# Value products and feed-forward products of an attention stage in 64-row tile pairs, begun four steps into a unit

### Which function is being tuned?

```python
xn = layernorm(x)                                   # x: (2, 8192, 1024)
Q, K = rope(xn @ Wq + bq, xn @ Wk + bk); V = xn @ Wv + bv
S = einsum('bhqd,bhkd->bhqk', Q, K)                 # 16 heads of 64
ctx = softmax(causal(S) / 8) @ V
s = ctx @ Wo + bo
h = layernorm(gelu(xn @ ternary(W_fc).T)) ; g = silu(h @ ternary(W_proj).T)
y = x + s * g
```

### What does the change do?

Value products: each of the two products per head is cut into two 64-key halves, which run in two 64-row tiles. A round is one half for head A in one tile and the other half for head B in the other tile; the second round comes a step later and swaps them. In every unit but the first the rounds of its steps k begin at step 4 + k // 2 at the earliest, so that two steps' worth run in each step until they are two steps behind again. `Pb` has 5 buffers. The feed-forward products run as pairs as well: the low 64 rows of block m beside the high 64 rows of block m - 1, in slots that are given out by a new rule. xn5 is reloaded in two halves. The context banks are copied whole (two copies), and halves are shifted between partitions afterwards from SBUF. `zst` has 2 buffers, and the output bias `bob` lies elsewhere and is loaded after the attention.

```diff
@@ buffers
-    zst = [sbB(f"zst{i}", [128, 512]) for i in range(4)]
+    zst = [sbB(f"zst{i}", [128, 512]) for i in range(2)]
-    Pb = [sbB(f"Pb{i}", [128, 1024], BF16) for i in range(3)]
+    Pb = [sbB(f"Pb{i}", [128, 1024], BF16) for i in range(5)]
+    ey = sbB("ey", [128, 512])
@@ order of the work
-    FILL0, FILL1 = 64, 1184
-    def slots(G):
-        k = G - G0[STEPS[G][0]]
-        return 0 if not FILL0 <= G < FILL1 else 10 if k == 2 else 1
-    SLOTS = [slots(G) for G in range(NSTEP)]
-    FILL = [8 * 4 * HCN * sum(SLOTS[:G]) // sum(SLOTS) for G in range(NSTEP + 1)]
+    AV1 = [[] for _ in range(NSTEP + 4)]
+    AV2 = [[] for _ in range(NSTEP + 4)]
+    for G in range(NSTEP):
+        u, k = STEPS[G][0], G - G0[STEPS[G][0]]
+        at = G + 2 if u == 0 else max(G + 2, G0[u] + 4 + k // 2)
+        AV1[at].append(G)
+        AV2[at + 1].append(G)
+    NB = 4 * HCN
+    FILL0 = 40
+    FILL = [0]
+    hold = FILL0
+    for G in range(NSTEP):
+        k, a, n = G - G0[STEPS[G][0]], STEPS[G][4], FILL[-1]
+        if G < hold or 4 <= k < 7 or a >= 2:
+            more = 0
+        elif a == 1 or k >= 7:
+            more = 2 if a == 0 and G % 2 else 1
+        else:
+            more = 2
+        more = min(more, 8 - n % 8, 8 * (NB + 1) - n)
+        FILL.append(n + more)
+        if more and (n + more) % 8 == 0:
+            m = (n + more) // 8
+            hold = G + (7 if m % HCN < 2 and 1 < m < NB else 2)
...
@@ sync_program
         for G in range(NSTEP):
+            if G in RELOAD_AT:
+                tt = RELOAD_AT[G]
+                e.wait_ge(s_fl, HCN * tt)
+                e.dma_start(out=xn5[0:64, :], in_=xn_dram[tt, 0:64, :]).then_inc(q_xl, 16)
...
                 if hc == HCN - 1 and tt + 1 < 4:
                     e.wait_ge(s_f, n + 1)
-                    e.dma_start(out=xn5[:], in_=xn_dram[tt + 1]).then_inc(q_xt, 16)
+                    e.dma_start(out=xn5[64:128, :], in_=xn_dram[tt + 1, 64:128, :]).then_inc(q_xh, 16)
...
         attn_over(e)
+        e.dma_start(out=bob[:], in_=bo_r).then_inc(q_bo, 16)
@@ tensor_program
-        def weigh(G):
-            u, q, s, kc, a = STEPS[G]
-            if DIAG[G]:
-                e.wait_ge(s_mask, NDIAG[G + 1])
+        def weigh(H, kind, second):
+            u, q, s, kc, a = STEPS[H]
+            first, last = kc == 0 and not second, kc == NST[s] - 1 and second
+            if not second:
+                if DIAG[H]:
+                    e.wait_ge(s_mask, NDIAG[H + 1])
+                else:
+                    e.wait_ge(s_ex, H + 1)
+                if first and u:
+                    e.wait_ge(s_ue, u)
+            P = Pb[H % 5]
+            wA, wB = Vsb[:, 192 * kc:192 * kc + 128], Vsb[:, 192 * kc + 64:192 * kc + 192]
+            pA, pB = P[:, 128 * a:512], P[:, 512 + 128 * a:1024]
+            oA, oB = cA[:, 128 * a:512], cB[:, 128 * a:512]
+            if kind == 0:
+                e.matmul(oA, wA[0:64], pA[0:64], start=first, stop=last)
+                mm = e.matmul(oB, wB[64:128], pB[64:128], start=first, stop=last, tile_position=(64, 0))
             else:
-                e.wait_ge(s_ex, G + 1)
-            first, last = kc == 0, kc == NST[s] - 1
-            if first and u:
-                e.wait_ge(s_ue, u)
-            P = Pb[G % 3]
-            e.matmul(cA[:, 128 * a:512], Vsb[:, 192 * kc:192 * kc + 128], P[:, 128 * a:512], start=first, stop=last)
-            e.matmul(cB[:, 128 * a:512], Vsb[:, 192 * kc + 64:192 * kc + 192], P[:, 512 + 128 * a:1024],
-                     start=first, stop=last).then_inc(s_pv, 1)
+                e.matmul(oB, wB[0:64], pB[0:64], start=first, stop=last)
+                mm = e.matmul(oA, wA[64:128], pA[64:128], start=first, stop=last, tile_position=(64, 0))
+            mm.then_inc(s_pv if second else s_r1, 1)
+        def ffn_low(n, fc):
...
+                if n >= 2:
+                    e.wait_ge(s_zc, n - 1)
+            mm = e.matmul(fps[n % 2][:], wfc[0:64, hc * D + fc * 128:hc * D + (fc + 1) * 128],
+                          xn5[0:64, fc * 512:(fc + 1) * 512], start=(fc == 0), stop=False)
+            if fc == 7:
+                mm.then_inc(s_fl, 1)
+        def ffn_high(n, fc):
+            tt, hc = divmod(n, HCN)
+            if fc == 0:
+                e.wait_ge(s_fl, n + 1)
...
+            mm = e.matmul(fps[n % 2][:], wfc[64:128, hc * D + fc * 128:hc * D + (fc + 1) * 128],
+                          xn5[64:128, fc * 512:(fc + 1) * 512], start=False, stop=(fc == 7),
+                          tile_position=(64, 0))
             if fc == 7:
                 mm.then_inc(s_f, 1)
+        def ffn_slot(k):
+            m, fc = divmod(k, 8)
+            if m < NB:
+                ffn_low(m, fc)
+            if m:
+                ffn_high(m - 1, fc)
-        for G in range(NSTEP + 2):
+        for G in range(NSTEP + 4):
             if G < NSTEP:
                 scores(G)
+            if AV1[G] + AV2[G] and AV1[G - 1]:
+                e.wait_ge(s_r1, AV1[G - 1][-1] + 1)
+            elif AV1[G] + AV2[G] and AV2[G - 1]:
+                e.wait_ge(s_pv, AV2[G - 1][-1] + 1)
+            for H in AV2[G]:
+                weigh(H, G % 2, True)
+            for H in AV1[G]:
+                weigh(H, G % 2, False)
+            if G < NSTEP:
                 for k in range(FILL[G], FILL[G + 1]):
-                    ffn_in(k)
-            if G >= 2:
-                weigh(G - 2)
+                    ffn_slot(k)
@@ scalar_program
-            if G >= 3:
-                e.wait_ge(s_pv, G - 2)
+            if G >= 5:
+                e.wait_ge(s_pv, G - 4)
@@ vector_program
-            e.tensor_copy(out=rs[0:64, :], in_=cA[64:128, :])
-            e.tensor_copy(out=rs[64:128, :], in_=cB[0:64, :])
-            e.tensor_copy(out=cx[0:64, :], in_=cA[0:64, :])
-            e.tensor_copy(out=cx[64:128, :], in_=cB[64:128, :]).then_inc(s_ue, 1)
+            e.tensor_copy(out=cx[:], in_=cA[:])
+            e.tensor_copy(out=ey[:], in_=cB[:]).then_inc(s_ue, 1)
+        def unit_shift(u, i):
+            if i == 0:
+                e.wait_ge(s_ue, u + 1)
+                e.tensor_copy(out=rs[0:64, :], in_=cx[64:128, :])
+                e.tensor_copy(out=rs[64:128, :], in_=ey[0:64, :]).then_inc(s_sh, 1)
+            else:
+                e.wait_ge(s_sh, 2 * u + 1)
+                e.tensor_copy(out=cx[64:128, :], in_=ey[64:128, :]).then_inc(s_sh, 1)
...
-            if u and 2 <= k < 14:
-                unit_norm(u - 1, k - 2)
+            if u and 2 <= k < 4:
+                unit_shift(u - 1, k - 2)
+            if u and 4 <= k < 16:
+                unit_norm(u - 1, k - 4)
```

More of the change, by code:

```diff
@@ L131, in build @@
     wo_sb = sbD("wo_sb", [128, 8 * D], BF16)
-    bob = sbD("bob", [128, D])
     hT = [sbD(f"hT{i}", [128, HCN * 256], BF16) for i in range(2)]
@@ L144, in build @@
     rstdc = sbD("rstdc", [128, 16])
+    bob = sbD("bob", [128, D])
     esD.close()
@@ L194, in build @@
     s_mask = S("masked")
+    s_r1 = S("pv_first_rounds")
     s_pv = S("pv")
     s_ue = S("unit_copied")
+    s_sh = S("unit_halves_shifted")
     s_nr = S("unit_norm_steps")
@@ L202, in build @@
     q_wp = [S("q_wp0"), S("q_wp1")]
-    q_xt = S("q_xt")
+    q_xl = S("q_xn_low_rows")
+    q_xh = S("q_xn_high_rows")
+    s_fl = S("fc_low_half_done")
     s_f = S("fc_done")
     s_zc = S("fc_copied")
-    q_z = [S(f"q_z{i}") for i in range(4)]
+    q_z = [S(f"q_z{i}") for i in range(2)]
     q_w2 = S("q_w2")
@@ L251, in build @@
     PREP = {(FREE[n] if n < 96 else FREE[96 + 3 * (n - 96)]): ji for n, ji in enumerate(TILE_STEPS)}
-    FILL0, FILL1 = 64, 1184
-    def slots(G):
-        k = G - G0[STEPS[G][0]]
-        return 0 if not FILL0 <= G < FILL1 else 10 if k == 2 else 1
-    SLOTS = [slots(G) for G in range(NSTEP)]
-    FILL = [8 * 4 * HCN * sum(SLOTS[:G]) // sum(SLOTS) for G in range(NSTEP + 1)]
-    FDONE = [next(G for G in range(NSTEP) if FILL[G + 1] >= 8 * n + 8) for n in range(4 * HCN)]
-    BLOCKS_AT = {G: [n for n in range(4 * HCN) if FDONE[n] == G] for G in set(FDONE)}
+    AV1 = [[] for _ in range(NSTEP + 4)]
[22 more added lines that the diff above has]
+            hold = G + (7 if m % HCN < 2 and 1 < m < NB else 2)
+    assert FILL[-1] == 8 * (NB + 1)
+    FLOW = [next(G for G in range(NSTEP) if FILL[G + 1] >= 8 * n + 8) for n in range(NB)]
+    FDONE = [next(G for G in range(NSTEP) if FILL[G + 1] >= 8 * n + 16) for n in range(NB)]
+    BLOCKS_AT = {G: [n for n in range(NB) if FDONE[n] == G] for G in set(FDONE)}
+    RELOAD_AT = {FLOW[HCN * tt - 1]: tt for tt in range(1, 4)}
     FREE_AT = {G0[4 * q + 3] + 16 * r + 15: (q + 1, r) for q in range(7) for r in range(4)}
@@ L294, in ffn1_over @@
         e.wait_ge(s_zc, 4 * HCN)
-        for i in range(4):
-            e.wait_ge(q_z[i], 16 * HCN)
+        for i in range(2):
+            e.wait_ge(q_z[i], 16 * 2 * HCN)
     def prep_over(e):
@@ L363, in sync_program @@
             load_kv(0, r)
-        e.dma_start(out=xn5[:], in_=xn_dram[0]).then_inc(q_xt, 16)
```

(71 more changed lines are left out.)

### Where does the old version spend its time?

The page is one execution under the profiler, slowest core; times in us unless marked ns, Lnnn a source line. Parts: engine busy times, 40 slices in busy tenths (PEclk is TensorE's granted clock), DMA queues, the critical chain, the costliest instruction groups (busy, mean ns, idle before and its releaser), DMA issues.

```text
span 2370.4 us, 36449 instructions; the slowest of 8 cores (2356.0 to 2370.4 us)
## 1 busy us (share of the span) xinstructions
PE 2123.2 (90%) x10431; PEld 802.5 (34%) x10636; DVE 1300.6 (55%) x2451; ACT 1652.7 (70%) x1988; POOL 172.1 (7%) x266
## 2 busy tenths in 40 slices
PE   2799999999958779979999899998999989799998
PEld 1344444444412222223232232322322322344444
DVE  3465656656446564554465275464555531676766
ACT  1454544545458759979989889988899899645551
POOL 2010100000001100000000000000000000111110
PEclk9899999999979989999999999999999999899999
DMA  9796886857453641331331421412322253454451
GB/s 203 205 268 187 237 255 178 268 193 232 160 169 107 152 128 54 116 103 54 99 93 59 147 72 54 143 60 93 112 72 94 76 122 110 142 161 155 150 166 55
DMA packets 122606, 326.31 MB, mean 138 GB/s; under 512 B 10928, under 2 KB 47920, under 8 KB 118832
## 3 DMA queue, kind: packets, MB, share of 16 engines
q1 hardware_dynamic: 84208, 201.79, 28.9%
q0 software_dynamic: 38208, 122.17, 17.2%
HBM read 235.84 MB, written 96.47 MB: 140 GB/s over the span
## 4 chain that ended last, share of the span: by engine, by line
PE 55%; ACT 16%; DVE 12%; issue 9%; DMA 5%; another core or an unknown queue 1%; DVEq 0%; ACTq 0%; SPq 0%; POOLq 0%
ACT Pb L806 13%; PE psS L595 9%; PE psS L497 9%; PE pb L529 8%; PE pb L611 8%; PE pb L625 7%; PE pb L612 6%; PE pb L674 2%; DMA wfb<-WfT 2%; PE psS L481 1%; ACT hT L817 1%; PE psS L515 1%; DMA masks<-mask 1%; DVE cx L1020 1%; DMA xn<-xn_dram 1%
## 5 line engine op out<-in xcount | busy, mean ns | idle before, releaser
L806 ACT ACTIVATE Pb<-psS,bias 128x1024 bf16<-128x1024 f32 (+3 forms) x1280 | 1172.8, 990 | 183.0 <-PE psS L597 171.3
L611 PE MATMUL pb<-Pb,Vsb 128*128 128x512 bf16 (+3 forms) x1257 | 444.9, 354 | 56.7 <-DVE cx L1020 22.5
L595 PE MATMUL psS<-Q_sb,Ksb 64*128 64x512 bf16 (+3 forms) x1280 | 456.6, 357 | 30.4 <-ACT Pb L806 11.9
L612 PE MATMUL pb<-Pb,Vsb 128*128 128x512 bf16 (+3 forms) x1273 | 447.9, 352 | 14.1 <-DVE cx L1020 11.4
L597 PE MATMUL psS<-Q_sb,Ksb 64*128 64x512 bf16 (+3 forms) x1280 | 458.9, 359 | 0.0
L625 PE MATMUL pb<-xn,wfc 128*128 128x512 bf16 x938 | 338.0, 391 | 34.4 <-DMA xn<-xn_dram 22.0
L1055 DVE TENSOR_TENSOR Pb<-Pb,masks 128x256 bf16<-128x256 bf16 x512 | 147.0, 289 | 350.7 <-ACT Pb L806 347.6
L595 PEld LDWEIGHTS psS<-Q_sb,Ksb 64*128 64x128 bf16 x1280 | 118.6, 93 | 507.5 <-issue 498.2
L497 PE MATMUL psS<-xnT,Wk_sb 128*128 128x512 bf16 x998 | 238.6, 391 | 41.1 <-DMA masks<-mask 24.9
L529 PE MATMUL pb<-Wv_sb,xnT 128*128 128x512 bf16 x1000 | 229.2, 379 | 1.3
L674 PE MATMUL pb<-wpp,hT 128*128 128x512 bf16 x1003 | 226.6, 380 | 3.0 <-ACT hT L817 1.9
(11 more groups left out here) (121 smaller groups left out, 2039.4 us busy)
## 6 DMA issues: line engine op xcount, KB each, us to landing
xt<-x_kv SPq DMA_DIRECT2D x64, 512.0 KB, 10.6
z_dram<-zst SPq DMA_DIRECT2D x128, 256.0 KB, 2.4
zb<-z_dram POOLq DMA_DIRECT2D x64, 512.0 KB, 4.5
V_dram<-Vst SPq DMA_DIRECT2D x16, 1536.0 KB, 14.9
Vsb<-V_dram SPq DMA_DIRECT2D x32, 768.0 KB, 7.6
tab<-tabk SPq DMA_DIRECT2D x16, 1024.0 KB, 8.1
gt<-WfT POOLq DMA_DIRECT2D x32, 512.0 KB, 9.3
K_dram<-kr SPq DMA_DIRECT2D x64, 256.0 KB, 5.3
```

The costliest lines, as they stand in the source:

```text
L595: e.matmul(b[:, 128 * a:512], Ksb[0:64, 128 * kc:128 * (kc + 1)], Q_sb[0:64, qc + 128 * a:qc + 512], start=True, stop=True)
L611: e.matmul(cA[:, 128 * a:512], Vsb[:, 192 * kc:192 * kc + 128], P[:, 128 * a:512], start=first, stop=last)
L612: e.matmul(cB[:, 128 * a:512], Vsb[:, 192 * kc + 64:192 * kc + 192], P[:, 512 + 128 * a:1024], start=first, stop=last).then_inc(s_pv, 1)
L806: e.activation(out=Pb[G % 3][:].rearrange("p (h t) -> p h t", h=2)[:, :, 128 * a:512], in_=psS[G % 2][:].rearrange("p (h t) -> p h t", h=2 ...
```

### How long did it take before?

| | us |
|---|---|
| median of 3 runs (2365.99 to 2498.14) | 2370.59 |
| profiled execution, its own time | 2371.98 |
| its span on the slowest core | 2370.4 |
| PE busy | 2123.2 (90%) |
| ACT busy | 1652.7 (70%) |
| DVE busy | 1300.6 (55%) |
| first and last start of an exponential | 670.3, 2014.7 |

### What was predicted before the run?

The prediction bounded the attention gain by about 171 us of ScalarE idle time before the exponentials, left 50 us idle and charged 5 us for the output bias: 2371 - 121 + 5 = 2255 us, 2205 to 2335 in 8 of 10 cases.

### What happened to the run time?

Run time went down by 4.7%.

The changed kernel took 2252.89 to 2260.02 us in four runs, against 2365.99 to 2370.59 us in three before: a ratio of 0.9527, 95% interval 0.9505 to 0.9549, or 4.7% less. The profiled execution took 2255.64 us, its slowest core spans 2254.0 us.

What follows compares the result with a forecast made beforehand.

Steps and rivals of the forecast that it cites:

- A passage costs about 0.09 us, two in each step: Attention stage, TensorE: each switch between 64-row and 128-row work costs about 0.09 us extra, twice a step; pairs remove both.
- The forecast's one step: A diagonal step of the attention stage: 1.07 us becomes about 0.89 with all products in 64-row pairs, below a full exponential.
- ScalarE is the floor: Attention stage, 670 to 2015 us: ScalarE's exponentials alone are busy 1172.8 us, a full one taking 1.05 us.
- the bound of 171 us: Attention stage: the gain is at most about 171 us, ScalarE's idle time until TensorE has finished scores (171.3 of 183.0 us).
- The late start takes the wait on the copied context off ScalarE: Attention stage: starting a unit's value products late, with five exponential buffers, removes this wait from ScalarE; no size given.
- the row it points at: The profile rows before the change, cited for ScalarE's idle time and the wait on the copied context.
- The split reload of xn takes most of its stall: Attention stage: reloading xn in two halves removes most of the stall at that reload; no size given.
- 50 us of the 171 us of ScalarE's idle time remain: Attention stage: 50 us stay idle, citing 41 us idle at 800 to 1000 us and PE waiting for its own rounds.
- 121 us off idle time: Attention stage: the gain subtracted in the sum, the 171 us of ScalarE idle time with 50 us left idle.
- The 5 us for the output bias: After attention: a charge of 5 us because the output bias is loaded only then.
- The strongest rival: Weight loads into 64-row tiles not hidden: 0.09 us for each of 4.2 pairs, step 1.27 us, about 2480 us; slower 0.11.

### Why the prediction came out right, and where its sum did not

The forecast was 2255 us with 2205 to 2335 as its range; the runs took 2252.89 to 2260.02 us, against 2365.99 to 2370.59 us before. The main cause is the one it named. TensorE no longer passes between 64-row and 128-row work twice a step: a step with two feed-forward slots takes 1.08 us in pairs and 1.29 us with whole products in the same order, and with all products whole again the kernel took 2344.3 us against 2246.7 us (medians over cores), 97.6 us of a gain of 110.9 us by the same measure. Without the late start, pairs were worth 83.1 us (2292.5 against 2375.6 us). With the feed-forward products alone whole it took 2329.0 us.

**A passage costs about 0.09 us, two in each step.** Right, as read from starts in one step: 0.31 us between kinds against 0.22 us within. But not each one lies on the path: with passages left only in the 662 of 1280 steps that hold feed-forward work, 82.3 of the 97.6 us were lost. The other steps had slack, because ScalarE took longer than TensorE there. The forecast's one step, 1.07 us before and 0.89 us after, is one with a single feed-forward product. The changed kernel puts two into 370 of its steps, which take 1.08 us, and one or none into the others; it is their average that falls below ScalarE's pace.

**ScalarE is the floor, 1172.8 us of exponentials, 1.05 us for a full one.** This step was wrong, though it did no harm to the total. ScalarE's busy time was 1203.6 us with whole products, 1172.8 us in the kernel before and 1153.4 us in the changed one, for the same 1280 exponentials. Where exponentials follow each other without a gap, their records overlap, and the busy time, a union, counts the overlap once. In the changed kernel six full ones in a row cover 6.14 us; the fourth begins 2.99 us after the first, so one every 1.00 us. In the kernel before eight cover 8.29 us; without the 1.11 us of the last one that is 7.18 us for seven, one every 1.03 us, with TensorE's steps of 1.07 and 0.86 us beside them. So the forecast's 1.05 us was in part TensorE's pace, seen in ScalarE's records without any idle time. A step of 0.89 us was not 0.16 us below the floor but 0.11 us, and the bound of 171 us left out what the busy time could give. The rows, of the kernel before and then of the changed one:

```profile
1479.13 8.29 ACT L806 ACTIVATE Pb<-psS,bias 128x1024 bf16<-128x1024 f32 x8
```

```profile
1477.87 6.14 ACT L877 ACTIVATE Pb<-psS,bias 128x1024 bf16<-128x1024 f32 x6
...
1480.86 3.15 ACT L877 ACTIVATE Pb<-psS,bias 128x1024 bf16<-128x1024 f32 x3
```

**The late start takes the wait on the copied context off ScalarE.** Right in kind, and without a size: the row it points at has 11.4 us of this wait, the two value products together 33.9 us. With the late start alone taken back the kernel took 2292.5 us, 45.8 us more, with 52.2 us of TensorE waiting for the copies. The forecast did not see that the new rule, which gives out the slots of feed-forward products, had taken away most of the seven or eight feed-forward products that TensorE ran ahead of that wait before: in the old kernel the new rule alone costs 67.7 us. So the change's own parts pull against each other: the rule loses, the late start and the other edits win it back, and pairs are the net gain.

**The split reload of xn takes most of its stall.** The stall went, from 22.0 us to 1.7 us, but not by the split: in the kernel before with the new slot rule alone, which reloads xn undivided as ever, it was 3.4 us. The rule leaves six steps without feed-forward work behind each of the blocks around a reload.

**50 us of the 171 us of ScalarE's idle time remain, some of them early, by the ternary work and the lower clock.** 69.7 us remained of the 171.3 us that end with the scores, and 85.7 of 183.0 us in all. The place was right: of the 69.7 us, 56.6 us lie before 1000 us. The waits of the changed kernel from 668 to 1000 us (us, times, longest):

```profile
ACT Pb L877 <- PE psS L635: 56.6, 35, 11.7
DVE ta L1058 <- DMA wfb<-WfT: 42.7, 19, 6.5
...
PE pb L670 <- DVE zst L1120: 28.1, 9, 8.8
```

VectorE waits in order for the weights of the ternary work, 42.7 us; behind it waits the copy of a feed-forward block, behind that TensorE with the next block, and behind TensorE's queue the scores. The timeline shows the longest wait of TensorE's:

```profile
813.07 0.75 DVE L1058 TENSOR_SCALAR ta<-wfb,thr 128x1024 bf16<-128x1024 f32 x1 [6.55 <-DMA wfb<-WfT]
...
814.40 0.68 DVE L1120 COPY zst<-pb 128x512 f32<-128x512 f32 x1
...
815.23 0.58 PE L670 MATMUL pb<-xn,wfc 64*128 64x512 bf16 x1 [8.77 <-DVE zst L1120]
...
816.94 1.11 ACT L877 ACTIVATE Pb<-psS,bias 128x1024 bf16<-128x1024 f32 x1 [9.44 <-PE psS L635]
```

After such a wait the granted clock is low as well. From 811 to 821 us it was 0.50, the lower of TensorE's two levels, pairs followed at 0.43 us (815.61, 816.04) and not at 0.22, and ScalarE was busy for 2.44 us. Of the 60 us that ScalarE is idle before 1000 us, 22 us fall into the stretches at half the clock, 40 us long together. That the chain is the cause of the rest was read from the waits and not tried. After 1000 us ScalarE is nearly saturated, as the busy time by stretch shows (window and length, busy and count, granted clock, DMA share, GB/s), first before, then after:

```profile
670.00:1000.00 330.00, 271.72 (x295) 0.93 0.41 118
1000.00:2015.00 1015.00, 901.00 (x986) 0.98 0.30 93
```

```profile
670.00:1000.00 330.00, 281.32 (x308) 0.94 0.41 129
1000.00:1897.00 897.00, 871.04 (x973) 0.99 0.33 101
```

An exponential of any size came every 1.03 us in the later stretch before (1015 / 986) and every 0.92 us after (897 / 973); in the early stretch only 1.12 became 1.07.

**The two errors cancelled.** The forecast took 121 us off idle time and nothing off busy time; measured were 97.3 and 19.4 us, 116.7 us together. That 2255 us was met to a few us is luck in this part; the range did not need it. The 5 us for the output bias, loaded late, have no run of their own; all that the kernel grew behind the start of the last exponential is 2.3 us.

**The strongest rival was that the loads for 64-row tiles aren't hidden, 2480 us.** It fell with the first timeline after: where pairs follow at 0.21 to 0.22 us, the loads begin 0.06 to 0.22 us ahead of their products. Its price does not come out of its own terms: 0.22 us more in each of 1280 steps would be some 280 us and a total of about 2650 us, and a step has 3.8 pairs on average (scores, two rounds, 1032 slots in 1280 steps) and not 4.2.

### What carries over to other kernels?

Where an engine's products alternate between two row tilings, read the distance of starts within a kind and across kinds; the difference times the passages of the steps in which that engine is behind is the prize, and cutting all products to one tiling can take it. A busy time without idle time beside it is no floor: an engine that is fed late can show as full all the same, so compare with the densest row of the same instruction. When work is moved away from a wait that it used to cover, look for what covers the wait now.

### What did the runs show of the hardware that was not expected?

- A weight load was hidden behind products of its own row tiling and not across a change: 0.31 to 0.32 us from the scores pair to the first 128-row product, and 0.31 us back, against 0.21 to 0.22 us within either kind. The first load of the other kind begins only then, with its product at most 0.01 us behind it. Two 64-row halves of one 128-row product, in two tiles, cost no more than the whole product.
- The same 1280 exponentials were 1153.4 us, 1172.8 us or 1203.6 us busy, by how closely they followed each other, while a single full one lasts 1.11 us alone; back to back they came every 1.00 us. The Trainium skill, page "ScalarE: Activation LUTs", section "What ACT_TABLE_LOAD costs", says that such instructions overlap by about 93 ns when back to back; here the overlap is (1280 x 1.020 - 1153.4) / 1280 = 0.12 us on average in the changed kernel, so more than that, and the measurement decides.
